# Moving the seventh block's FFN wholly inside the last block's attention, with VectorE in ScalarE's place

## The edit

For the block `NB - 2`, the seventh, VectorE does what ScalarE did: the evictions of xq_t, spread_scale, hid_t and hq_t, the middle taps, and both halves of the rounding. Its part from hid_t on moves from steps 130 to 142 to steps 125 to 128. The other blocks are as they were.

```diff
-            late = k == NB - 2
-            add(e + (18 if late else 14), "hid_t", k, 0)
-            add(e + (18.5 if late else 14.5), "hid_t", k, 1)
-            add(e + (18.5 if late else 14.5), "max_h", k, 0)
-            add(e + (19 if late else 15), "max_h", k, 1)
-            f = e + (21.5 if late else 15.5)
-            add(f, "scale_h", k, 0)
-            add(f, "round_h", k, 0)
-            add(f + 0.5, "round_h", k, 1)
-            add(f + 1, "hq_t", k, 0)
-            add(f + 1.5, "hq_t", k, 1)
-            last = e + (29.5 if late else 18)
-            add(last, "down", k, 0)
-            add(last + 0.5, "store", k, 0)
+            early = 0.5 if k == NB - 2 else 0
+            h = e + 14 - 2 * early
+            add(h, "hid_t", k, 0)
+            add(h + 0.5, "hid_t", k, 1)
+            add(h + 0.5, "max_h", k, 0)
+            add(h + 1, "max_h", k, 1)
+            add(h + 1.5 - early, "scale_h", k, 0)
+            add(h + 1.5 - early, "round_h", k, 0)
+            add(h + 2 - early, "round_h", k, 1)
+            add(h + 2.5 - 2 * early, "hq_t", k, 0)
+            add(h + 3 - 2 * early, "hq_t", k, 1)
+            add(h + 4 - 2 * early, "down", k, 0)
+            add(h + 4.5 - 2 * early, "store", k, 0)
...
+DVE_EVICTS = NB - 2
...
+                    if k == DVE_EVICTS and kind in ("xq_t", "spread_scale", "tap", "hid_t", "round_h", "hq_t"):
+                        continue
...
-                        act.wait_ge(h_added, n + 1)
+                        act.wait_ge(h_added, n + (k < DVE_EVICTS))
...
+                    elif kind == "xq_t" and k == DVE_EVICTS:
+                        dve.wait_ge(filled, JOB[task] + 1)
+                        nc.vector.tensor_copy(a_t[:, :], sides16[bank][:, 0:S]).then_inc(emptied[bank], 1)
+                    elif kind == "spread_scale" and k == DVE_EVICTS:
+                        dve.wait_ge(filled, JOB[task] + 1)
+                        nc.vector.tensor_copy(back_rows[:, :], side[:, 0:S]).then_inc(emptied[bank], 1)
+                    elif kind == "tap" and k == DVE_EVICTS:
+                        wait_emptied(dve, ("up", k, t))
...
+                        for c in (2 * t, 2 * t + 1):
+                            nc.vector.tensor_scalar(y[:, c, :], hid[:, c, 1:S + 1], conv_sb[:, c, 1:2], conv_sb[:, c, 3:4],
+                                                    ALU.mult, ALU.add).then_inc(tapped, 1)
+                    elif kind == "hid_t" and k == DVE_EVICTS:
+                        dve.wait_ge(filled, JOB[task] + 1)
+                        dve.wait_ge(h_quant[t], NTH[task] // QT)
+                        nc.vector.tensor_copy(h_tmp[:, t, :], side[:, :]).then_inc(emptied[bank], 1)
+                    elif kind == "hq_t" and k == DVE_EVICTS:
+                        dve.wait_ge(filled, JOB[task] + 1)
+                        nc.vector.tensor_copy(h_t[:, t, :, :].rearrange("p c n -> p (c n)"), sides16[bank][:, 0:HID]).then_inc(emptied[bank], 1)
+                    elif kind == "round_h" and (t == 0 or k == DVE_EVICTS):
...
-                        nc.vector.tensor_scalar(h_q[:, t, :], h_tmp[:, t, :], ROUND, None, ALU.subtract).then_inc(h_quant[0], 1)
+                        nc.vector.tensor_scalar(h_q[:, t, :], h_tmp[:, t, :], ROUND, None, ALU.subtract).then_inc(h_quant[t], 1)
```

More of the change, by code:

```diff
@@ L851, in _ @@
                         dve.wait_ge(h_scaled, NTH[task] + 1)
-                    elif kind == "round_h" and t == 0:
+                    elif kind == "xq_t" and k == DVE_EVICTS:
[6 more added lines that the diff above has]
+                        wait_emptied(dve, ("up", k, t))
+                        dve.wait_ge(filled, JOB[[q for q in JOB if q[0] == "hid_t"][2 * (NTH[task] // 2) - 1]] + 1)
+                        for c in (2 * t, 2 * t + 1):
[9 more added lines that the diff above has]
+                    elif kind == "round_h" and (t == 0 or k == DVE_EVICTS):
                         if NTH[task] >= QT:
```

## The computation

```python
x = x + xattn0(ctx, ctx, layernorm(x))            # softmax over 512 keys, 16 heads of 8
x = x + ffn0(layernorm(x))
x = x + xattn1(layernorm(x), ctx, ctx, mask)
x = x + ffn1(layernorm(x))

def ffn1(x):                                       # D 128, hidden 512
    h = bit_linear(x, w1)                          # "up"
    h = depthwise_conv1d(h, conv_w) + conv_b       # 3 taps along the tokens: "tap" (middle) and "conv"
    h = silu(h)                                    # "silu": tanh on ScalarE, product on VectorE
    return bit_linear(h, w2)                       # "down"

def act_quant(x):                                  # per token; "max_h", "scale_h", "round_h"
    scale = 127.0 / clip(max(abs(x), axis=-1), 1e-05)
    return clip(round(x * scale), -128, 127) / scale
```

## The kernel as it stood

| | before |
|---|---|
| median of 3 runs | 342.53 us (341.65 to 343.82) |
| the profiled execution's own time | 344.57 us |
| its span | 342.8 us |
| PE (TensorE matmul) busy | 277.7 us, 81% |
| DVE (VectorE) busy | 256.3 us, 75% |
| ACT (ScalarE) busy | 210.0 us, 61% |
| chain that ended last | PE 54%, DVE 16%, ACT 11%, issue 9%, DMA 6% |

### Profiler output for the unedited kernel

One profiled execution on the slowest core, in us unless ns is written; L12 is line 12 of the kernel. 1 busy time (PEld: TensorE's weight loads), 2 busy tenths in 40 slices (PEclk: granted clock), 3 DMA queues, 4 the chain that ended last, 5 costly groups with the idle time before them and its releaser, 6 DMA issues.

```text
span 342.8 us, 14761 instructions
## 1 busy us (share of the span) xinstructions
PE 277.7 (81%) x6274; PEld 170.7 (50%) x6274; DVE 256.3 (75%) x683; ACT 210.0 (61%) x457; POOL 102.5 (30%) x220
## 2 busy tenths in 40 slices
PE   3228899888988899999997878999999887987432
PEld 1103555555655455756664435666666445644221
DVE  4229887997877996787788797777689987563683
ACT  3013377757775777576766767666665756796353
POOL 6828735004440773055305000163301000100100
PEclk9759899999999999999999999999999999999755
DMA  4625976400442094225122500024110000000000
GB/s 134 153 92 149 197 235 188 95 4 2 136 89 62 6 232 97 52 71 121 49 54 94 95 2 2 21 97 94 50 50 5 2 3 16 7 2 3 2 15 17
DMA packets 20375, 23.98 MB, mean 70 GB/s; under 512 B 2358, under 2 KB 17622, under 8 KB 19542
## 3 DMA queue, kind: packets, MB, share of 16 engines
q1 hardware_dynamic: 19484, 22.31, 24.6%
q10 hardware_dynamic: 826, 0.72, 0.7%
HBM read 13.44 MB, written 9.37 MB: 67 GB/s over the span
## 4 chain that ended last, share of the span: by engine, by line
PE 54%; DVE 16%; ACT 11%; issue 9%; DMA 6%; ACTq 1%; POOL 1%; SPq 0%; DVEq 0%; POOLq 0%
PE st L872 19%; PE sm L872 11%; PE pv L926 10%; PE side L872 10%; ACT probs L578 5%; DVE row_max L703 4%; DMA qst<-q_scratch 3%; DVE masked L706 3%; DMA q_scratch<-q_parts 2%; PE side L1015 1%; DVE y L834 1%; ACT k_f L609 1%; ACTq L354 1%; ACT y L669 1%; DMA ctx_sb<-ctxT 1%
## 5 line engine op out<-in xcount | busy, mean ns | idle before, releaser
L578 ACT ACTIVATE probs<-st 128x512 f32<-128x512 f32 x256 | 138.4, 591 | 6.2 <-PE st L872 5.7
L872 PE MATMUL sm<-kst,qst 128*32 128x512 bf16 x1024 | 105.3, 389 | 21.9 <-DMA qst<-q_scratch 14.0
L872 PE MATMUL st<-qst,kst 128*32 128x256 bf16 x2048 | 105.7, 275 | 7.8 <-ACT probs L578 5.5
L703 DVE TENSOR_REDUCE row_max<-sm 128x1 f32<-128x512 f32 x128 | 83.6, 685 | 30.3 <-PE sm L872 28.8
L706 DVE CUSTOM_DVE_ANT_0 masked<-sm,mask_max 128x512 bf16<-128x512 f32 x128 | 85.9, 686 | 26.1 <-PE sm L872 24.8
L872 PEld LDWEIGHTS st<-qst,kst 128*32 128x32 bf16 x2048 | 57.7, 97 | 52.2 <-ACT probs L578 15.0
L926 PE MATMUL pv<-probs,vst 128*32 128x256 f32 x1024 | 79.5, 381 | 0.4 <-ACT probs L578 0.3
L872 PE MATMUL st<-mask_exp,id 128*32 128x512 bf16 x512 | 52.0, 381 | 6.2 <-ACT probs L578 5.8
L872 PEld LDWEIGHTS sm<-kst,qst 128*32 128x32 bf16 x1024 | 30.4, 97 | 35.0 <-DMA qst<-q_scratch 14.6
L545 POOL CAST max_parts<-row_max 128x8 bf16<-128x8 f32 x32 | 7.0, 218 | 108.8 <-DVE row_max L706 82.3
L926 PEld LDWEIGHTS pv<-probs,vst 128*32 128x32 f32 x1024 | 31.2, 109 | 10.9 <-ACT probs L578 1.6
(11 more groups left out here) (121 smaller groups left out, 336.5 us busy)
## 6 DMA issues: line engine op xcount, KB each, us to landing
kst<-k_scratch SPq DMA_DIRECT2D x14, 384.0 KB, 5.5
k_scratch<-k_parts SPq DMA_DIRECT2D x7, 384.0 KB, 2.6
qst<-q_scratch SPq DMA_DIRECT2D x14, 192.0 KB, 5.3
k_scratch<-k_parts SPq DMA_DIRECT2D x7, 256.0 KB, 2.9
q_scratch<-q_parts SPq DMA_DIRECT2D x7, 192.0 KB
k_scratch<-k_parts SPq DMA_DIRECT2D x10, 128.0 KB, 2.8
q_scratch<-q_parts SPq DMA_DIRECT2D x7, 128.0 KB
ctx_sb<-ctxT SPq DMA_DIRECT2D x2, 256.0 KB, 3.0
```

The lines of the kernel that those rows point to most:

```text
L578: nc.scalar.activation(probs[step % NP][:, 2 * odd:2 * odd + 2, :], st[half % NST][:, :, :], ACT.Exp, scale=SCALES[layer]).then_inc(exp_do ...
L703: nc.vector.tensor_reduce(m_out, sm[count % 2][:, :], X, ALU.max).then_inc(max_taken, 1)
L872: ins = nc.tensor.matmul(out[c:c + 32], lhsT[:, c:c + 32], rhs, start=start, stop=stop)
```

## Expected

The prediction took TensorE's in-order stream, blocked by the seventh block's serial FFN chain, as the bound: +5.9 at the attention's end, -1.1 and -0.2 in the tail, +0.4 for the clock, sum +5.0, rounded down: 347.2 us, range 344.6 to 349.9.

## Measured

Slower: a run takes 1.8% more time than it did.

The kernel takes 349.79 us (median of 4 runs, 348.33 to 350.99) against 342.95 us before (4 runs, 341.65 to 343.82). The ratio is 1.0175, 95% interval 1.0137 to 1.0213: slower by about 6 us. The medians themselves lie 6.84 us apart, a quotient of 1.0199; why the ratio comes out lower isn't known, and its interval holds both. The profiled execution is the fastest of the four (348.33 us, span 346.2 us), and that of before, 344.57 us, lies 1.6 us above its median, so the two spans differ by only 3.4 us.

What follows compares the result with a forecast made beforehand.

Steps and rivals of the forecast that it cites:

- ScalarE's gain becomes a wait: Seventh block's FFN: about 2 us of taps leave ScalarE, but tanh waits for VectorE's convolution; second silu still ends at 310.0 to 310.3 us.
- The chain of 8.6 us: Last block's attention: serial links from the hidden tile's transposes through maxima, rounding and down projection to the last weighted sum, about 8.6 us.
- the end of the attention: Last o_raw eviction, forecast to end near 319.3 us rather than 313.4, +5.9 us.
- The tail gives back 1.1 us at the head transposes: After the attention: head transposes, no longer behind the y transposes, start 1.5 us after o_raw's end instead of 2.6, -1.1 us.
- The other two terms: Tail: VectorE's scale and rounding no longer delay the last norm, -0.2 us; TensorE's waits may lower its clock earlier, about +0.4.

## Looking back

### Why the prediction was right, and which of its terms were off

**Main cause.** The prediction was that TensorE, which takes its instructions in order, would wait for the seventh block's serial FFN chain with the last block's weighted sums stuck behind it. This is what costs the time: the last attention result was evicted 22.97 us after the seventh block's norm, in place of 16.96 us, so 6.0 us later, and the whole kernel went from 342.95 to 349.79 us (ratio 1.0175, 1.0137 to 1.0213). With the new schedule alone and every operation left on its old engine the same 22.93 us and a ratio of 1.0167 were measured. With the new engines alone and the old schedule it was 16.72 us and 1.0044. So the move of the steps makes the loss, and the move of work to VectorE doesn't. With the schedule alone ScalarE's stream was blocked too: the last exponentials stood behind its rounding there and ended at 317.5 us, while in the change they had ended at 312.5 us and only TensorE's stream was blocked, as predicted.

**Where the 6.0 us lie.** With only the hidden tile's transposes, evictions and maxima early, and TensorE's waits filled so that its clock stayed full, 19.21 us passed from norm to last eviction: 2.25 us come from the wait for the second silu and the two transposes, the other 3.76 us from the quantised transposes and the down projection ahead of the last weighted sums. With these jobs alone put behind the last weighted sums, and VectorE's rounding left early, it was 20.66 us in a trace with the clock at half for about 3.4 us; from the hidden tile's first transposes to the last weighted sum 5.79 us passed there against 4.33 at full clock, which is all of the difference. So the 3.76 us come from those jobs standing in TensorE's stream, and not from VectorE's early rounding.

**ScalarE's gain becomes a wait: right.** Taking the taps (2.2 us in all) off ScalarE cost VectorE 1.5 us (forecast 1 us) and moved the end of the second silu only from 14.3 to 14.0 us after the norm, since tanh waits for VectorE's convolution, and ScalarE then idled 2.10 us ahead of its first tanh.

**The chain of 8.6 us: right in sum, with two links mis-sized.** The prediction added up the links from the second silu to the last weighted sum. From the end of the second silu to the start of the last eviction 8.96 us passed. The evictions to SBUF took 0.69 us on VectorE, not the 0.55 us read from ScalarE's. The prediction counted both quantised evictions (1.1 us) and no transposes between; on the chain were one transpose of 0.41 and one copy of 0.42 us, as the first pair overlapped the second rounding. Waits of about 0.15 us ahead of each TensorE job were left out. The chain came out 0.36 us longer than forecast and its start 0.25 us sooner, so that the end of the attention, +5.9 us by forecast and +6.01 measured, is hit more closely than the links: that much is luck.

**The tail gives back 1.1 us at the head transposes: too much.** These are the last block's own transposes behind the attention, which before stood behind those of the hidden tile. They started 2.28 us after the last eviction's start against 3.04 before, so 0.76 us came back. The step that failed is the reading that they could start 1.5 us after the eviction ends; they need both token halves' head evictions, and started 1.9 us after it. The other two terms held in this trace: from the last residual sum to its norm 2.36 us passed in place of 2.53, 0.17 us less (forecast 0.2), and the output projection, for which the clock was forecast to cost about 0.4 us, took 1.08 us at a granted 0.50 in place of 0.65. With the new schedule alone, where TensorE waited 1.22 us for the rounding in place of 2.17, it took 0.65 us; in the change with its waits filled it took 1.08 us again. So the half clock there is measured, but that the waits brought it isn't shown. In all the tail gave 0.64 us back, against 0.9 us forecast.

**The time.** The traces give +6.01 - 0.64 = +5.4 us, the ratio about +6.0 us, the medians +6.8 us; the prediction was +5.0 us, rounded down to 347.2 us. The measured 349.79 us lies only 0.1 us inside the range of 344.6 to 349.9 us: the mechanism was right, but that the time fell inside is luck, as the forecast change was 1 us too small by the ratio and 1.8 us by the medians. What lies between traces and times isn't explained. In the six experiments the time by the ratio differs from that by the one trace by -0.5 to +1.1 us. A falling clock during the waits would fit, but with those waits filled with spare matmuls the change still had a ratio of 1.0169, so that was not shown.

### What to carry to other kernels

A side chain that is moved earlier into a busy stretch must have its inputs ready at its place in every in-order stream that it enters; if each link waits for another engine, the links set the pace of all that is queued behind them. So before moving work "into the gaps", add up the chain from its last input and compare it with what the stream still has to do: here 9.0 us of chain met a stream with 5.2 us left to do (from the second silu to the last eviction, with only the hidden tile's part early and the clock full), and the difference is the 3.8 us that the rest of the chain cost. Work of the last stage that already hides in another chain's waits, as this FFN did in the tail, costs little where it is: here 0.64 us could be had for 6.0.

### What the runs showed of the hardware

The granted TensorE clock fell to half in a stretch that looked safe. In the kernel with only the hidden tile early, TensorE idled 1.8 us, worked 0.6 us, idled again for 1.55 us, and 0.1 us into that second wait, at about 308.1 us, the clock halved and stayed so until about 314.9 us (0.56 granted from 308 to 309 us, 0.50 to 314, 0.53 to 315, 1.00 after), the last 5.3 us of it with TensorE busy. In the trace of the change the same stream with the same waits kept the full clock, and with TensorE's later jobs behind the attention it fell at about 310.5 us, late in the second wait, for 3.4 us. One trace therefore doesn't tell what a short wait costs: norm to last eviction was 21.70 us with the fall and 19.21 us with the waits filled. The Trainium skill, page "TensorE: Matmul & The Clock Gate", Part 1, section "What's actually happening", says that the throttled state is the default and activity lifts it, and that how many matmuls at a kernel's start run at the low clock varies from run to run. Such a variation shows here in mid-kernel too, with 0.50 and 1.00 granted behind the same wait.

In both traces with spare matmuls the clock was full where they stood; since it was so in the change without them, one trace of each doesn't show that they held it up. It wasn't later: the output projection 3 us after the attention took 1.08 us in the change with filled waits, against 0.65 us before.
